# A recommendation tower on eight cores: the first gather issued ahead, biases added later, the sum of the remaining fields on GpSimd

## The diff under test

The row numbers of the first gather are worked out ahead of the rest, and the gather is issued at once. Only chunk 1 of the weights is held back, until that gather is issued. The constants are loaded without waiting for the integers. The first product of an N1 accumulator starts it, and the biases of N1 and N2 are added at piece 3; their preparation moves from pieces 1 and 2 to 3, and that of the negated fields from 3 to 2. Warming goes from 70 to 52 matmuls. The remaining fields are summed on GpSimd, from the transposed fields in `xt`, in 17 passes of 128x512 f32; the eight TensorE steps and the two VectorE passes go.

```diff
-GATHERS_BEFORE = {2: 2, 3: 4}
+GATHERS_BEFORE = {1: 1}
-WARMING, WARMING_LATE = 70, 10
+WARMING, WARMING_LATE = 52, 10
 # gpsimd
+            pool.wait_ge(not_row_ready, 1)
+            pool.indirect_dma_start(not_rows[:, :], None, table, bass.IndirectOffsetOnAxis(ap=not_at[:, :], axis=0))\
+                .then_inc(rows_in[0], 16)
+            nc.gpsimd.memset(issue_mark[:, 0:1], 0.0).then_inc(gathers_issued, 1)
             pool.wait_ge(row_ready, 1)
-            for g in range(GROUPS):
+            for g in range(1, GROUPS):
...
+            pool.wait_ge(share_ready, 1)
+            pool.wait_ge(spare_kept, 2)
+            pool.wait_ge(pair_kept, 6)
+            nc.gpsimd.tensor_scalar(not_rest[:, :, :], xt[:, 2], share[:, 2:3], 1.0, ALU.mult, ALU.mult)\
+                .then_inc(rest_step, 1)
+            for i, slot in enumerate((3, 4, 5, 6, 7, 8, 0, 1)):
+                if slot == 0:
+                    pool.wait_ge(t_ready, 2)
+                pool.wait_ge(rest_step, 2 * i + 1)
+                nc.gpsimd.tensor_scalar(rest_part[:, :, :], xt[:, slot], share[:, slot:slot + 1], 1.0, ALU.mult, ALU.mult)\
+                    .then_inc(rest_step, 1)
+                pool.wait_ge(rest_step, 2 * i + 2)
+                nc.gpsimd.tensor_tensor(not_rest[:, :, :], not_rest[:, :, :], rest_part[:, :, :], ALU.add)\
+                    .then_inc(rest_step if slot != 1 else rest_kept, 1)
             pool.wait_ge(or_lo, 2)
+            pool.wait_ge(rest_kept, 1)
             nc.gpsimd.memset(aux_raw, 0.0).then_inc(aux_zeroed, 1)
 # scalar
-            act.wait_ge(ints_in, 16)
             act.dma_start(cst[:, :], consts).then_inc(consts_in, 16)
 # vector
+            link(V.scalar_tensor_tensor(out=mine_rows, in0=fields_f, scalar=mine, in1=rows_f,
+                                        op0=ALU.is_equal, op1=ALU.mult))
+            link(V.tensor_reduce(not_f, mine_rows, AX.X, ALU.add))
+            V.tensor_copy(not_at[:, :], not_f).then_inc(not_row_ready, 1)
...
             def z_turned(half):
+                dve.wait_ge(rest_kept, 1)
                 wait_turned(O2, half)
 # tensor
-                                     bias[:, HALF * half:HALF * (half + 1)], start=True, stop=False, skip_group_check=True)
+                                     bias[:, HALF * half:HALF * (half + 1)],
+                                     start=(s, half) != (N1, 0), stop=False, skip_group_check=True)
...
             pe.wait_ge(consts_in, 16)
-            pe.wait_ge(bias_picked, 1)
-            pe.wait_ge(bias_lo, 1)
-            add_bias(N1)
-            add_bias(N2)
             pe.wait_ge(rows_in[0], 16)
...
             for n in range(PIECES):
+                if n == END[N1, 0]:
+                    pe.wait_ge(bias_picked, 1)
+                    pe.wait_ge(bias_lo, 1)
+                    add_bias(N1)
+                    add_bias(N2)
...
                 products(n)
-                if n in REST_AT:
-                    turn_rest(REST_AT.index(n))
```

More of the change, by code:

```diff
@@ L32 @@
 LOADED_APART = tuple(range(CHUNKS - 3, CHUNKS))
-GATHERS_BEFORE = {2: 2, 3: 4}
+GATHERS_BEFORE = {1: 1}
 PAIR_TURN_AT, PAIR_KEEP_AT = (5, 9, 11), (10, 14, 17)
 SETUP_REST_AT = 19
-REST_AT = [START[O1] + 4 + 2 * i for i in range(KT)]
-REST_KEEP_AT = 57
 AUX_AT, AUX_SPLIT_AT = 36, 48
@@ L126, in tower @@
         not_rest = sb("not_rest", [P, KT, B])
+        rest_part = sb("rest_part", [P, KT, B])
         z = sb("z", [P, 2, 4, B])
-        rest_fold = sb("rest_fold", [P, GROUPS, B])
         h1 = sb("h1", [P, D1 // P, B])
@@ L132, in tower @@
         issue_mark = sb("issue_mark", [P, GROUPS])
-        small = sb("small", [P, 400])
+        small = sb("small", [P, 480])
+        not_at = sb("not_at", [P, 1], INT32)
         row_at = sb("row_at", [P, GROUPS], INT32)
@@ L148, in tower @@
         in_pair, slot_f, rest, other_rest = keep(PAIR_SLOTS * F), keep(PAIR_SLOTS * F), keep(F), keep(F)
-        count, inv, twice, once, t_share, share_f = keep(1), keep(1), keep(1), keep(1), keep(2), keep(2 * F)
-        rest_f, rest_share = keep(GROUPS * F), keep(GROUPS)
+        count, inv, twice, apart, mine, mine_rows, not_f = keep(1), keep(1), keep(1), keep(1), keep(1), keep(F), keep(1)
+        place_f, fields_f, nots_f, slot_back = keep(1), keep(F), keep(2), keep(F)
+        share_f, share = keep(SLOTS * F), keep(SLOTS)
         ints_in, consts_in, out_done = sem("ints_in"), sem("consts_in"), sem("out_done")
@@ L160, in tower @@
         bias_zeroed, gathers_issued = sem("bias_zeroed"), sem("gathers_issued")
-        row_ready, slot_ready, rest_ready, spare_kept = (
-            sem("row_ready"), sem("slot_ready"), sem("rest_ready"), sem("spare_kept"))
-        rest_added, rest_kept = sem("rest_added"), sem("rest_kept")
+        not_row_ready, row_ready, slot_ready, share_ready, spare_kept = (
+            sem("not_row_ready"), sem("row_ready"), sem("slot_ready"), sem("share_ready"), sem("spare_kept"))
+        rest_step, rest_kept = sem("rest_step"), sem("rest_kept")
         bias_hi, bias_lo, bias_picked = sem("bias_hi"), sem("bias_lo"), sem("bias_picked")
@@ L236, in _ @@
             nc.gpsimd.memset(bias_raw, 0.0).then_inc(bias_zeroed, 1)
+            pool.wait_ge(not_row_ready, 1)
+            pool.indirect_dma_start(not_rows[:, :], None, table, bass.IndirectOffsetOnAxis(ap=not_at[:, :], axis=0))\
+                .then_inc(rows_in[0], 16)
+            nc.gpsimd.memset(issue_mark[:, 0:1], 0.0).then_inc(gathers_issued, 1)
             pool.wait_ge(row_ready, 1)
-            for g in range(GROUPS):
-                to = not_rows[:, :] if g == 0 else pair_rows[:, g - 1, :]
-                pool.indirect_dma_start(to, None, table, bass.IndirectOffsetOnAxis(ap=row_at[:, g:g + 1], axis=0))\
+            for g in range(1, GROUPS):
+                pool.indirect_dma_start(pair_rows[:, g - 1, :], None, table,
+                                        bass.IndirectOffsetOnAxis(ap=row_at[:, g:g + 1], axis=0))\
                     .then_inc(rows_in[g], 16)
-                nc.gpsimd.memset(issue_mark[:, g:g + 1], 0.0).then_inc(gathers_issued, 1)
+            pool.wait_ge(share_ready, 1)
[12 more added lines that the diff above has]
+                    .then_inc(rest_step if slot != 1 else rest_kept, 1)
             pool.wait_ge(or_lo, 2)
+            pool.wait_ge(rest_kept, 1)
             nc.gpsimd.memset(aux_raw, 0.0).then_inc(aux_zeroed, 1)
@@ L293, in _ @@
             for n in range(PIECES):
-                if n == 2:
+                if n == 3:
                     act.wait_ge(bias_in, 32)
                     nc.scalar.activation(bias[:, :], bias_raw, ACT.Copy).then_inc(bias_hi, 1)
-                if n == 3:
+                if n == 2:
                     for half in range(2):
@@ L405, in _ @@
             dve.wait_ge(ints_in, 16)
-            V.tensor_tensor(rows_f, ids, starts, ALU.add)
+            V.tensor_copy(place_f, places[:, 0:1])
+            V.tensor_copy(fields_f, fields)
+            V.tensor_copy(nots_f, nots)
+            link(V.tensor_tensor(rows_f, ids, starts, ALU.add))
+            link(V.tensor_tensor(apart, nots_f[:, 1:2], nots_f[:, 0:1], ALU.subtract))
+            link(V.scalar_tensor_tensor(out=mine, in0=apart, scalar=place_f, in1=nots_f[:, 0:1],
+                                        op0=ALU.mult, op1=ALU.add))
+            link(V.scalar_tensor_tensor(out=mine_rows, in0=fields_f, scalar=mine, in1=rows_f,
+                                        op0=ALU.is_equal, op1=ALU.mult))
+            link(V.tensor_reduce(not_f, mine_rows, AX.X, ALU.add))
+            V.tensor_copy(not_at[:, :], not_f).then_inc(not_row_ready, 1)
             V.tensor_tensor(grid(below, F), each(fields, F), along(fields, F), ALU.is_lt)
@@ L438, in setup_rest @@
             def setup_rest():
-                V.tensor_scalar(once, twice, -1.0, 1.0, ALU.mult, ALU.add)
                 link(V.tensor_reduce(rest, in_pair.rearrange("p (s f) -> p f s", f=F), AX.X, ALU.max))
+                V.tensor_scalar(share_f[:, 0:F], slot_of, 0.0, None, ALU.is_equal)
+                link(V.tensor_scalar(slot_back, slot_of, -1.0, None, ALU.add))
+                V.tensor_tensor(grid(share_f[:, F:], F), along(fields, F), each(slot_back, F), ALU.is_equal)
                 link(V.tensor_scalar(rest, rest, -1.0, 1.0, ALU.mult, ALU.add))
[L443 to L456, removed]
+                link(V.tensor_reduce(count, rest, AX.X, ALU.add))
+                V.tensor_tensor(grid(share_f, SLOTS), grid(share_f, SLOTS), each(rest, SLOTS), ALU.mult)
+                link(V.tensor_scalar(count, count, 1.0, float(PAIR_SLOTS // 2), ALU.mult, ALU.add))
+                link(V.reciprocal(inv, count))
+                link(V.tensor_reduce(share, grid(share_f, SLOTS), AX.X, ALU.add))
+                V.tensor_scalar(share, share, inv, None, ALU.mult).then_inc(share_ready, 1)
             def wait_turned(s, half):
@@ L487, in _ @@
             for n in range(PIECES):
-                if n == 1:
+                if n == 3:
```

(5 more changed lines are left out.)

## The program it belongs to

```python
e = stack([tbl_f[ids[:, f]] for f in range(8)], axis=1)           # 512 x 8 x 1024
x_not = e[:, not_idx]                                             # fields 2, 3
t = tanh(relu(x_not @ Wn1 + bn1) @ Wn2 + bn2)
iv = e with fields not_idx set to t
def pair_fuse(pairs, W1, b1, W2, b2):
    v = concat([iv[:, pairs[:, 0]], iv[:, pairs[:, 1]]], -1)      # 2048 wide
    return relu(v @ W1 + b1) @ W2 + b2
and_out = pair_fuse([[0, 1], [2, 3]], Wa1, ba1, Wa2, ba2)
or_out  = pair_fuse([[4, 5]], Wo1, bo1, Wo2, bo2)
remaining = 1 for each field in no pair                           # here fields 6, 7
z = (and_out.sum(1) + or_out.sum(1) + einsum('bfh,f->bh', iv, remaining)) / count
h = relu(concat([z, dense_ctx]) @ W_top1 + b_top1)                # 1040 -> 512
y = relu(h @ W_top2 + b_top2) @ W_top3                            # 512 -> 256 -> 1
```

## Where the time went without the edit

| what | value |
|---|---|
| median of 3 runs (lowest to highest) | 137.37 us (136.53 to 137.83) |
| the profiled execution: span of the slowest core (all cores) | 138.6 us (131.8 to 138.6) |
| busy: PE, PEld, DVE, ACT, POOL | 128.1, 111.3, 99.5, 90.2, 6.2 us |
| moved by DMA | 38.65 MB, mean 279 GB/s |
| DMA share of the slowest core, 22 to 120 us | 0.97 to 1.01 |
| TensorE's granted clock there, 40 to 120 us | 0.81 |
| POOL memset of 128x1024 f32 (L236) | 0.95 us |

### Profiler output for the unedited kernel

How to read it: one execution, slowest core, us unless ns; L and a number is a source line. 1 busy time by engine, 2 the same in 40 slices (tenths; PEclk the granted TensorE clock), 3 DMA queues, 4 the chain that set the end, 5 groups by cost and what they waited for, 6 DMA issues and landing times.

```text
span 138.6 us, 1756 instructions; the slowest of 8 cores (131.8 to 138.6 us)
## 1 busy us (share of the span) xinstructions
PE 128.1 (92%) x624; PEld 111.3 (80%) x624; DVE 99.5 (72%) x138; ACT 90.2 (65%) x119; POOL 6.2 (4%) x14
## 2 busy tenths in 40 slices
PE   6992089999999899999999999999999999998994
PEld 6992079888888688888888888898888888887992
DVE  3713276945389899999998759729973999976901
ACT  0350509935699995999776789078907969477430
POOL 3380000000000000001000000000000000000000
PEclk9999658988888888888888888888888888888887
DMA  5799999999999999999999999999999999500000
GB/s 48 227 313 289 306 331 359 328 336 324 352 355 314 341 348 312 331 341 343 312 336 326 338 354 339 342 331 353 342 341 326 314 287 393 215 4 0 0 5 0
DMA packets 6410, 38.65 MB, mean 279 GB/s; under 512 B 850, under 2 KB 978, under 8 KB 2434
## 3 DMA queue, kind: packets, MB, share of 16 engines
q1 hardware_dynamic: 5474, 35.67, 76.9%
q0 software_dynamic: 576, 2.10, 5.1%
q10 hardware_dynamic: 352, 0.77, 1.8%
HBM read 38.54 MB, written 0.00 MB: 278 GB/s over the span
## 4 chain that ended last, share of the span: by engine, by line
PE 79%; DMA 9%; ACT 6%; issue 1%; DVE 1%; ACTq 1%
PE PS L663 59%; DMA xt<-biases 8%; PE PS L601 6%; PE PS L558 4%; PE PS L589 4%; ACT w_part L263 3%; PE PS L574 3%; PE PS L722 2%; ACT xt L313 1%; DMA int_in<-ints 1%; PE PS L669 1%; DVE bias L495 1%; ACTq L255 1%; ACT out_rows L271 1%; ACT bias L296 1%
## 5 line engine op out<-in xcount | busy, mean ns | idle before, releaser
L435 DVE TENSOR_TENSOR w_part<-w_raw,w_part 128x1024 fp32r<-128x1024 f32 (+1 forms) x69 | 80.3, 1204 | 20.5 <-ACT w_part L263 20.4
L263 ACT ACTIVATE w_part<-w_raw 128x1024 fp32r<-128x1024 f32 (+1 forms) x69 | 68.9, 1040 | 7.9 <-DMA w_raw<-weights 4.3
L663 PE MATMUL PS<-w_part,not_x 128*128 128x512 f32 x112 | 29.9, 426 | 0.0
L663 PEld LDWEIGHTS PS<-w_part,not_x 128*128 128x128 f32 x112 | 23.2, 211 | 4.4
L663 PE MATMUL PS<-w_part,and_x 128*128 128x512 f32 x96 | 25.9, 435 | 0.0
L663 PEld LDWEIGHTS PS<-w_part,and_x 128*128 128x128 f32 x96 | 20.8, 218 | 4.1
L663 PE MATMUL PS<-w_part,or_x 128*128 128x512 f32 x64 | 18.9, 443 | 0.0
L663 PE MATMUL PS<-w_part,not_h 128*128 128x512 f32 (+1 forms) x80 | 18.5, 389 | 0.0
L271 ACT ACTIVATE out_rows<-PS 128x512 f32<-128x512 f32 (+1 forms) x12 | 6.8, 565 | 16.3 <-PE PS L663 16.3
L663 PEld LDWEIGHTS PS<-w_part,not_h 128*128 128x128 f32 x80 | 14.6, 219 | 1.8
L663 PEld LDWEIGHTS PS<-w_part,or_x 128*128 128x128 f32 x64 | 13.4, 219 | 2.2
(11 more groups left out here) (90 smaller groups left out, 69.7 us busy)
## 6 DMA issues: line engine op xcount, KB each, us to landing
w_raw<-weights SPq DMA_DIRECT2D x31, 1024.0 KB, 11.9
w_raw<-weights SPq DMA_DIRECT2D x6, 512.0 KB, 8.7
w<-w_top ACTq DMA_DIRECT2D x1, 512.0 KB, 24.7
cst<-consts ACTq DMA_DIRECT2D x1, 103.0 KB
xt<-aux ACTq DMA_DIRECT2D x2, 42.5 KB
xt<-biases ACTq DMA_DIRECT2D x2, 28.0 KB
pair_rows<-table,row_at POOLq DMA_INDIRECT x3, 17.7
int_in<-ints SPq DMA_DIRECT2D x1, 18.0 KB, 1.8
```

The source lines that it names most:

```text
L263: nc.scalar.activation(w_part[:, n % W_SLOTS, 0, k], raw_piece(n)[:, k], ACT.Copy).then_inc(w_hi, 1)
L435: V.tensor_tensor(w_part[:, n % W_SLOTS, 1, k], raw_piece(n)[:, k], w_part[:, n % W_SLOTS, 0, k].bitcast(FP32), ALU.subtract).then_inc(w_l ...
L663: ins = nc.tensor.matmul(accumulator(s, half), x_part, w, start=False, stop=False, skip_group_check=True)
```

## Timing with the edit

New time over old: 1.0448, so slower.

The changed kernel takes 144.13 us (143.11 to 147.47, 4 runs), the one before 137.6 us (136.53 to 138.26, 4 runs): a ratio of 1.0448, 95% interval 1.036 to 1.0535. It is slower by some 6.5 us.

A forecast was written before the change was run, and what follows sets the result against it. Bound by TensorE on the slowest core (span 138.6 us) and by weight transfers on faster ones; afterwards by transfers: landing about 118.5 us, plus 13.5 and about 1.5 us, gives 133.5 us. Predicted 133.3 us, range 131.4 to 136.2.

The forecast's parts named there:

- The price of a GpSimd pass: GpSimd's 17 passes over 512 elements: 0.6 to 1 us each, 10 to 17 us, from near 43 us, hidden.
- The way to slower that was named: Passes over 2 us beside VectorE, ScalarE halted at piece 36 some 8 us, buffers full, DMA pausing; end near 139.5 us.
- The gain on TensorE: Slow core's TensorE: 8 us of remaining fields' products gone plus 11 us from an earlier start, 19 us ahead by itself.
- The sum itself: Slow core's end: last weights about 118.5 us, 13.5 us of work, about 1.5 us for lower clock, 133.5 us.
- The early start: First product no longer waits for biases; with row numbers early, products begin near 12 us instead of 22.94.
- transfers stay as they are: Weight DMA, engines at nine tenths or more from third to 34th slice: transfers hardly shorten, 38.65 MB stay 38.65 MB.
- most of TensorE's lead would turn into waiting for DMA: Slow core's TensorE, 19 us ahead by itself, mostly waits, since weights come no sooner; it becomes bound as the fast one.

The follow-up runs named there:

- the early part alone: Changed kernel (early gather, weights held once, fewer warming matmuls, biases at piece 3) with remaining fields summed by TensorE and VectorE again; 139.12 us, 1.0129 of the kernel before.

## Afterwards

### Why the prediction was wrong

The forecast was 133.3 us, in a range of 131.4 to 136.2, with a chance of 0.85 of faster; the time is 144.13 us, 4.5% above the kernel before. The main cause is the sum of the remaining fields on GpSimd: its 17 passes and VectorE's splits (the making of the second part of each piece of weights) slow each other, ScalarE is held up behind the passes, and the weight buffers come free too late. With the passes left out and all else as changed, the kernel took 138.49 us, 1.0065 of the kernel before, against 1.0448 with them.

- **The price of a GpSimd pass was the step that failed first.** It was taken from a memset, 0.95 us for 1,024 elements, which writes but reads nothing: 0.6 to 1 us for 512 elements, 10 to 17 us in all, from 43 us on, hidden before ScalarE's next need of GpSimd near 70 us. Measured: 2.02 us for a scaling, 1.83 us for an addition, 33.4 us in all, begun at 52.8 us (the shares come from VectorE only then) and ended at 87.8 us. The shortest scaling took 0.99 us and an addition with VectorE idle 1.26 us; nine and eight of these would be 19 us, an estimate from those two rows. So the forecast missed little of the price alone and most of the price beside VectorE.
- **That VectorE would be slower beside GpSimd wasn't in the sum.** A split of 1.22 us took up to 2.32 us while the passes ran, 1.67 us on average between 53 and 88 us, and a piece of weights comes every 1.55 us. The slowed splits were those that met an addition; each that began during one ended 1.08 us after it, about the length of a whole split, as if it had waited for it. This alone is enough for the whole loss: with ScalarE's halt taken away and the passes kept, the kernel took 144.74 us, ratio 1.054. Of GpSimd's work it is not the time that does it: memsets as long as the passes left the splits at 1.2 us, and with the auxiliary operands asked for later as well, so that ScalarE halted only 4.7 us for the memsets, the kernel ran at 0.9932 of the one before on that chip. The Trainium skill, GPSIMD Engine Reference, section 1 (Specifications), says that GpSimd shares its SBUF interfaces with VectorE and that instructions of VectorE with two SBUF inputs contend there; the split has two, and the trace agrees, with 2.32 us against 1.22 us. Which interface it is, no run here shows.
- **The way to slower that was named did occur, and was given too little.** It foresaw passes of over 2 us, ScalarE halted at piece 36 for some 8 us, and DMA pausing; measured were 1.83 and 2.02 us on average, 9.3 us, and a DMA share of 0.83 between 80 and 105 us. Its time of 139.5 us was too low, since it started from a gain that didn't exist. It also took the halt for the sole means. The halt is enough when long (15.7 us, with splits at full speed: 144.06 us), but with one of 4.7 us the kernel took 138.95 us; it isn't needed for the loss. Whether the 9.3 us alone would have been enough wasn't tried.
- **The gain on TensorE was read from an execution that wasn't the usual one.** The profile showed a span of 138.6 us with TensorE granted 0.81 of its clock, which lies between its two levels of 1.2 and 2.4 GHz, and without a gap after 47 us. The sign was there: that span alone is longer than the median time of a whole run, 137.37 us, though a device time lies about 2 us above the span. In ten of thirteen timed executions on the chip on which most runs were made, no core was under 0.949. There the sum taken from TensorE brought little: with it put nowhere the kernel took 138.49 us, with it on TensorE and the same early part 139.12 us, two times whose intervals overlap (1.002 to 1.011 and 1.0054 to 1.0205). On another chip the kernel before ran at a mean clock near 0.83 on most cores and took 139.91 us; the changed kernel with harmless memsets for its passes, granted 0.92 to 0.99, took 138.95 us there. So even against the low clock the whole change without its harm was worth 1 us, not the 4 us that were forecast.
- **The sum itself missed two terms besides.** It said: last weights at 118.5 us, 13.5 us of work and 1.5 us for a low clock, 133.5 us. In a profiled execution of the changed kernel without the passes the last wait for weights on the slowest core's chain ended at 121.48 us, 15.4 us followed, and the time was 1.85 us more than the span: 138.75 us. The landing was read from core 4, the first of eight to end, though the time is that of the last; without the passes the same wait ended on the eight cores between 114.0 and 121.5 us. The sum is a span and was given as a time. The length of what follows came out near the 15.0 us by luck: TensorE had its full clock there after 122 us.
- **The early start was right in kind and worth nothing.** Products began at 12.3 to 17.9 us on the eight cores with the early part alone, against 17.5 to 22.8 us before, where 12 us was forecast, and at 18.31 us on the slowest core of the changed kernel. The step that failed was that transfers stay as they are: by 47 us they were some 0.4 MB, 1.2 us, behind. With the early part alone the kernel took 139.12 us, 1.0129 of the kernel before. Which part of it delays the stream (the hold of chunk 1, the biases and constants asked for sooner, the gathers behind more weights) wasn't tried and is open.
- **That most of TensorE's lead would turn into waiting for DMA was right.** ScalarE waited for weights 27 to 33 us with the early part alone.

In the sum, as differences of the ratios at 137.6 us: early part +1.8 us, TensorE freed of the sum about -0.9 us (not clear of noise), passes on GpSimd +5.3 us, 6.2 us in all.

### What to carry to other kernels

Before work is moved to an idle engine, ask who else reads SBUF in that stretch: on GpSimd a two-input pass cost about four times what a memset costs per element (1.83 us for 512 against 0.95 us for 1,024), and it slowed the engine that feeds the critical stream. A stream behind a fixed number of buffers forgave short delays here and no long ones (a halt of 4.7 us against one of 15.7 us), so the question is whether an engine falls behind the rate at which data comes, and for how long. Two delays that hold up the same buffers at the same time didn't add: each alone cost as much as both. Read the time of a kernel on eight cores from the slowest core, not the fastest. And set the span of a profile against the timed runs, and its clock against other executions, before a saving is read from it.

### What the runs showed of the hardware that wasn't expected

- An addition of 128x512 f32 on GpSimd took 1.26 us beside an idle VectorE; beside a busy one, five of eight took 2.14 us and two 1.31 and 1.34 us. A scaling took 0.99 us at the shortest and up to 2.60 us. A memset of 128x1024 took about 1 us whatever VectorE did, and did not slow it.
- The two engines took turns rather than sharing. Rows of both from the changed kernel, core 5:

```profile
59.92 2.14 POOL L260 TENSOR_TENSOR not_rest<-not_rest,rest_part 128x512 f32<-128x512 f32 x1
60.84 2.31 DVE L462 TENSOR_TENSOR w_part<-w_raw,w_part 128x1024 fp32r<-128x1024 f32 x1
...
66.55 2.06 POOL L257 TENSOR_SCALAR rest_part<-xt,small 128x512 f32<-128x512 f32 x1
66.92 1.21 DVE L462 TENSOR_TENSOR w_part<-w_raw,w_part 128x1024 fp32r<-128x1024 f32 x1
...
86.50 1.26 POOL L260 TENSOR_TENSOR not_rest<-not_rest,rest_part 128x512 f32<-128x512 f32 x1
```

  The split at 60.84 began during an addition and ended 1.08 us after it. Over the eight cores all 40 splits that began during an addition ended 1.08 or 1.09 us after it and took 2.28 to 2.32 us. The 56 that met only a scaling took 1.21 to 1.22 us, and there the scaling was the slower one; the 40 that ran from a scaling into an addition took 1.37 to 1.63 us. So it was the additions that cost VectorE most. What makes a scaling give way wasn't tried.

- The Trainium skill, GPSIMD Engine Reference, section 3.1 (Elementwise — side-by-side cycle accounting), has 4,497 ns for an addition of 2,048 f32 elements. A quarter of that is 1.12 us, an estimate from that page, and the trace agrees roughly: the pass beside an idle VectorE took 1.26 us. The page's rate would have given 8 additions in 9 us, by the same estimate; beside VectorE they took 14.6 us.
- In the kernel before, TensorE ran on one chip at a mean clock of 0.949 or more in ten of thirteen executions, and on another near 0.83 on four to eight of its cores in every one. The changed kernel and all experiments made from it were granted 0.90 or more on every core; of these only the one with memsets and late auxiliary operands ran on the second chip. What sets the level wasn't tried.
